# Sorted rows kept as two f16 halves, turned by a transposing DMA, with W1 of the next pair put between the halves of W2

**Profile.** How to read it: one execution, slowest core, us unless ns; L and a number is a source line. 1 busy time by engine, 2 the same in 40 slices (tenths; PEclk the granted TensorE clock), 3 DMA queues, 4 the chain that set the end, 5 groups by cost and what they waited for, 6 DMA issues and landing times. The chain is left out here.

```text
span 2212.8 us, 41830 instructions
## 1 busy us (share of the span) xinstructions
PE 1811.5 (82%) x9799; PEld 1315.8 (59%) x9802; DVE 1283.4 (58%) x2921; ACT 554.9 (25%) x1147; POOL 1282.5 (58%) x1252
## 2 busy tenths in 40 slices
PE   1870788888899999999999799999877068989997
PEld 1860455555555555565565577777755057877776
DVE  2889344444454545555555699999856034544543
ACT  0554111111111111111111222222155034444443
POOL 1311677777777777777777255555457654444444
PEclk9999999999999999999999899999999579999999
DMA  3405777777777777777777333333245967787777
GB/s 139 165 0 218 227 237 234 235 229 237 238 233 236 233 238 233 236 232 233 234 232 216 105 114 114 105 109 114 80 175 213 334 143 149 158 155 157 157 144 127
DMA packets 166729, 407.62 MB, mean 184 GB/s; under 512 B 22699, under 2 KB 26796, under 8 KB 166702
## 3 DMA queue, kind: packets, MB, share of 16 engines
q0 software_dynamic: 87264, 261.88, 45.1%
q1 hardware_dynamic: 66018, 119.79, 16.0%
q10 hardware_dynamic: 13420, 25.65, 3.1%
HBM read 300.80 MB, written 106.44 MB: 184 GB/s over the span
## 5 line engine op out<-in xcount | busy, mean ns | idle before, releaser
L1505 POOL DMA_INDIRECT gathered<-gather_table,src_now x784 | 748.4, 955 | 288.5 <-issue 276.4
L1539 PE MATMUL ps_sum<-gathered,one_hot 128*128 128x512 f16 x1952 | 458.6, 382 | 77.8 <-DMA gathered<-gather_table,src_now 34.8
L1625 DVE TENSOR_SCALAR one_hot<-iota,tile_start,dst_col 128x128 bf16 x976 | 246.4, 337 | 243.2 <-issue 243.2
L1539 PEld LDWEIGHTS ps_sum<-gathered,one_hot 128*128 x1952 | 175.6, 98 | 321.4 <-issue 138.6
L1613 DVE TENSOR_TENSOR acc<-acc,ps_sum x245 | 168.5, 688 | 238.4 <-PE ps_sum L1539 236.6
L855 POOL DMA_INDIRECT out<-y,row_tokens x116 | 182.1, 1570 | 206.6 <-DVE y L1024 160.8
L142 PE MATMUL ps_qv<-w_qkv_thi,xn_tlo 128*128 128x512 f32 x392 | 172.5, 440 | 0.0
L247 POOL TENSOR_TENSOR acc<-proj_t,g 128x512 f32 (+1 forms) x49 | 63.6, 1298 | 169.9 <-DVE g L365 169.9
L142 PE MATMUL ps_qv<-w_qkv_thi,xn_thi 128*128 128x512 f32 x392 | 155.1, 396 | 0.0
L142 PE MATMUL ps_qv<-w_qkv_tlo,xn_thi 128*128 128x512 f32 x392 | 155.0, 395 | 0.0
L132 PE MATMUL ps_x_e<-ident,rows 128*128 128x128 f32 x432 | 59.3, 282 | 90.4 <-DMA rows<-sorted_rows 90.1
(11 more groups left out here) (311 smaller groups left out, 4123.5 us busy)
## 6 DMA issues: line engine op xcount, KB each, us to landing
rows<-sorted_rows SPq DMA_DIRECT2D x55, 516.0 KB, 5.0
gathered<-gather_table,src_now POOLq DMA_INDIRECT x784, 3.8
q_rows<-q ACTq DMA_DIRECT2D x49, 256.0 KB, 3.8
proj_rows<-q_rows SPq DMA_DIRECT2D x49, 256.0 KB, 2.7
out<-acc SPq DMA_DIRECT2D x49, 256.0 KB, 2.1
x_rows_b<-in_x SPq DMA_DIRECT2D x48, 256.0 KB, 4.0
proj_t<-in_x SPq DMA_DIRECT2D x48, 256.0 KB, 2.9
acc<-in_x ACTq DMA_DIRECT2D x6, 1792.0 KB, 16.9
```

What stands on the lines that cost most here:

```text
L1505: pool.indirect_dma_start(ring[:, g, e, :, :].rearrange("p a d -> p (a d)"), None, table, bass.IndirectOffsetOnAxis(src_now[b][:, g * GE + ...
L1539: last = pe.matmul(ps_sum[:, half, :], one_hot[:, half, e, :], ring[:, g, e, part, :], start=e == 0 and part == 0, stop=e == GE - 1 and pa ...
L1625: last = dve.tensor_scalar(one_hot[:, half, e, :], iota[:, :], start, dst_col[:, bass.ds(at * GE + e, 1)], ALU.add, ALU.is_equal)
```

**Old kernel.**

- time, median of 3: 2215.91 us (2213.95 to 2216.63)
- the profiled execution: 2214.51 us, span 2212.8 us
- busy in the span: PE 82%, DVE 58%, POOL 58%, ACT 25%
- `rows<-sorted_rows`, 55 issues: 516.0 KB each, median 5.0 us from issue to landing
- `out<-y,row_tokens`, 106 issues from 1800 us on: median 5.4 us to landing
- turns of the rows on PE, L132, 432 in all: 59.3 us busy, 90.4 us idle before them, 90.1 of it waiting for `rows`
- 1720 to 1740 us, tail of the scatter: PE 0.00 us busy, DMA share 1.02, 369 GB/s
- 1680 to 1700 us, routing: of 20 us: PE 18.34, DVE 12.40, ACT 13.24, POOL 15.43, DMA share 0.54

**Task.**

```python
router_logits = jnp.einsum('bsd,de->bse', x, Wg)
top_logits, top_idx = jax.lax.top_k(router_logits, TOP_K)
top_w = jax.nn.softmax(top_logits, axis=-1)
...
for e in range(E):
    h = jax.nn.silu(xt @ W1[e]) @ W2[e]
    out = out + cw[:, e:e + 1] * h
```

**Modification.** The routing stage writes the row of 512 f32 as 1024 f16: a high half, 1024 times the normalised value rounded to f16, by ScalarE, and a low half, the remainder, by a new VectorE instruction for each tile. The experts stage views `sorted_rows` as f16 and loads each pair by a transposing DMA straight into the turned layout, with a second small DMA for the four columns. The turns on TensorE and the copy of the four columns are gone; ScalarE and VectorE convert the two halves to fp32r from SBUF. Loads run up to four pairs ahead, one at a time. The order on TensorE becomes: second half of W1, first half of W2, first half of W1 of the next pair, second half of W2.

```diff
+METAS = 8
+ROW_SCALE = 1024.0
+LOADED_AHEAD = 4
...
                         act.copy(xn_t[n][:, :, :].rearrange("p c n -> p (c n)"), ps_x[b][:, :]).then_inc(x_copied, 1)
-                        act.copy(acc[:, t, 0:D], xn[n][:, :]).then_inc(acc_set, 1)
+                        act.activation(acc[:, t, 0:D].bitcast(F16)[:, 0:D], xn[n][:, :], ACT.Copy, scale=ROW_SCALE
+                                       ).then_inc(hi_part_set, 1)
...
+                def low_part(k, n):
+                    t = k * CHUNK + n
+                    dve.wait_ge(hi_part_set, t + 1)
+                    settle(dve)
+                    halves = acc[:, t, 0:D].bitcast(F16)
+                    dve.scalar_tensor_tensor(halves[:, D:2 * D], xn[n][:, :], ROW_SCALE, halves[:, 0:D],
+                                             ALU.mult, ALU.subtract).then_inc(lo_part_set, 1)
+
                 def normalise(k, n):
                     t = k * CHUNK + n
-                    dve.wait_ge(acc_set, t + 1)
+                    dve.wait_ge(lo_part_set, t + 1)
                     dve.tensor_scalar(xn[n][:, :], acc[:, t, 0:D], mean[:, bass.ds(t, 1)], rstd[:, bass.ds(t, 1)],
                                       ALU.subtract, ALU.mult).then_inc(xn_set, 1)
...
+                def swap(k, n):
+                    low_part(k - 1, n)
+                    normalise(k, n)
...
+        sorted_halves = sorted_rows.bitcast(F16)
...
-        rows = sb("rows", [P, 2, DW], F32)
-        meta = sb("row_meta", [P, 4, 2, META], F32)
+        x_h = sb("x_halves", [P, 2, 2 * C, 2 * P], F16)
+        meta = sb("row_meta", [P, METAS, 2, META], F32)
...
-        x_t = [sb(f"x_t{m}", [P, C, 2 * P], F32R) for m in ("hi", "lo")]
+        x_t = [sb(f"x_t{m}", [P, 2, C, 2 * P], F32R) for m in ("hi", "lo")]
...
                 def load(pair):
                     row = sp.value_load(pair_row[0:1, bass.ds(pair, 1)], min_val=0, max_val=NEXP * REGION - 2 * P)
-                    sp.dma_start(rows[:, :, :], sorted_rows[bass.ds(row, 2 * P), :]
-                                 .rearrange("(t p) d -> p t d", p=P)).then_inc(rows_loaded, 16)
+                    place = bass.ds(pair % 2, 1) if not isinstance(pair, int) else slice(pair % 2, pair % 2 + 1)
+                    sp.dma_start_transpose(x_h[:, place, :, :].rearrange("p a c r -> p (a c) r"),
+                                           sorted_halves[bass.ds(row, 2 * P), 0:2 * D]).then_inc(x_loaded, 16)
+                    place = bass.ds(pair % METAS, 1) if not isinstance(pair, int) else slice(pair, pair + 1)
+                    sp.dma_start(meta[:, place, :, :].rearrange("p a t m -> p (a t) m"),
+                                 sorted_rows[bass.ds(row, 2 * P), D:DW].rearrange("(t p) m -> p t m", p=P)
+                                 ).then_inc(meta_loaded, 16)
 
                 load(0)
-                sp.wait_ge(x_turned, 2)
-                sp.wait_ge(meta_copied, 1)
-                settle(sp)
-                load(1)
-
-                def expert(e):
+                for pair in range(1, LOADED_AHEAD):
+                    sp.wait_ge(x_loaded, 16 * pair)
+                    sp.wait_ge(meta_loaded, 16 * pair)
+                    if pair >= 2:
+                        sp.wait_ge(x_hi_set, pair - 1)
+                        sp.wait_ge(x_lo_set, pair - 1)
+                    load(pair)
+
+                def expert(e, b, final):
...
                     with sp.Fori(first, end) as g:
-                        sp.wait_ge(x_turned, 2 * g + 4)
-                        settle(sp)
-                        sp.wait_ge(meta_copied, g + 2)
-                        settle(sp)
-                        load(g + 2)
-
-                with sp.Fori(0, NEXP // 2 - 1) as j:
-                    for b in (0, 1):
-                        sp.wait_ge(weights_lo_set, 4 * j + 2 * b + 2)
-                        settle(sp)
-                        for to, w in zip(raw, (w1, w2)):
-                            sp.dma_start(to[b][:, :, :], w[bass.ds(2 * j + b + 2, 1)].rearrange(
-                                "e (c p) f -> p (e c) f", p=P)).then_inc(raw_loaded[b], 16)
-                        expert(2 * j + b)
-                for e in (NEXP - 2, NEXP - 1):
-                    expert(e)
-                sp.wait_ge(rows_loaded, pairs_of(sp) * 16 + 32)
+                        for landed, each in ((x_loaded, 16), (meta_loaded, 16)):
+                            sp.wait_ge(landed, each * g + each * LOADED_AHEAD)
+                            settle(sp)
+                        for done in (x_hi_set, x_lo_set):
+                            sp.wait_ge(done, g + LOADED_AHEAD - 1)
+                            settle(sp)
+                        load(g + LOADED_AHEAD)
...
-                def turn_rows(g):
-                    pe.wait_ge(rows_loaded, 16 * g + 16)
+                def first_layer(g, f, b):
+                    if f == 0:
+                        pe.wait_ge(x_hi_set, g + 1)
+                        pe.wait_ge(x_lo_set, g + 1)
+                    now = bass.ds(g % 2, 1) if not isinstance(g, int) else slice(g % 2, g % 2 + 1)
+                    cols = slice(f * P, (f + 1) * P)
+                    for c in range(C):
+                        for k, m in ((1, 0), (0, 1), (0, 0)):
+                            last = pe.matmul(ps_h[f][:, 0:2 * P], w1_t[b][k][:, c, cols],
+                                             x_t[m][:, now, c, :].rearrange("p a r -> p (a r)"),
+                                             start=c == 0 and k == 1, stop=c == C - 1 and k + m == 0)
+                    last.then_inc(h_ready, 1)
+
+                def second_layer(g, f, b):
+                    pe.wait_ge(s_lo_set, FC * g + f + 1)
                     for n in (0, 1):
-                        turn(pe, ps_x[n], rows[:, n, :], ident[:, :]).then_inc(x_turned, 1)
-
-                def pair(g, b):
-                    pe.wait_ge(x_lo_set, 2 * g + 2)
-                    for f in range(FC):
-                        product(pe, ps_h[f][:, 0:2 * P], [w[:, :, f * P:(f + 1) * P] for w in w1_t[b]], x_t
-                                ).then_inc(h_ready, 1)
-                    turn_rows(g + 1)
-                    for f in range(FC):
-                        pe.wait_ge(s_lo_set, FC * g + f + 1)
-                        for n in (0, 1):
-                            if f == 0:
-                                pe.wait_ge(y_set[n], g + 1)
-                            for k, m in ((1, 0), (0, 1), (0, 0)):
-                                last = pe.matmul(ps_y[n][:, :], s_t[k][:, f, n * P:(n + 1) * P], w2_t[b][m][:, f, :],
-                                                 start=f == 0 and k == 1, stop=f == FC - 1 and k + m == 0)
-                            if f == FC - 1:
-                                last.then_inc(y_ready, 1)
-
-                turn_rows(0)
-                with pe.Fori(0, NEXP // 2) as j:
-                    for b in (0, 1):
-                        pe.wait_ge(weights_lo_set, 4 * j + 2 * b + 2)
+                        if f == 0:
+                            pe.wait_ge(y_set[n], g + 1)
+                        for k, m in ((1, 0), (0, 1), (0, 0)):
+                            last = pe.matmul(ps_y[n][:, :], s_t[k][:, f, n * P:(n + 1) * P], w2_t[b][m][:, f, :],
+                                             start=f == 0 and k == 1, stop=f == FC - 1 and k + m == 0)
+                        if f == FC - 1:
+                            last.then_inc(y_ready, 1)
+
+                def pair(g, b, following):
+                    first_layer(g, 1, b)
+                    second_layer(g, 0, b)
+                    first_layer(g + 1, 0, following)
+                    second_layer(g, 1, b)
+
+                def expert(e, b, final):
+                    first, end = pairs_of_expert(pe, e)
+                    with pe.Fori(first, last_pair_of_expert(pe, e)) as g:
+                        pair(g, b, b)
+                    if not final:
+                        pe.wait_ge(weights_lo_set, 2 * e + 4)
                         settle(pe)
-                        first, end = pairs_of_expert(pe, 2 * j + b)
-                        with pe.Fori(first, end) as g:
-                            pair(g, b)
-                        pe.matmul(ps_mark[0:2, 0:2], ident[:, 0:2], ident[:, 0:2], start=True, stop=True
-                                  ).then_inc(weights_used, 1)
+                    pair(last_pair_of_expert(pe, e), b, 1 - b)
+
+                pe.sem_inc(y_ready, 1)
+                pe.wait_ge(weights_lo_set, 2)
+                first_layer(0, 0, 0)
+                every_expert(pe, expert)
...
-                def high_x(g, n):
-                    act.wait_ge(x_turned, 2 * g + n + 1)
-                    act.copy(x_t[0][:, :, n * P:(n + 1) * P], ps_x[n][:, :].rearrange("p (c r) -> p c r", c=C)
-                             ).then_inc(x_hi_set, 1)
+                def high_x(g):
+                    act.wait_ge(x_loaded, 16 * g + 16)
```

(180 more changed lines are left out.)

1 line of the change is left out of this document (removed).

**Estimate beforehand.** The prediction took a load-to-load loop to bound the experts stage before and DMA after, at 7.2 us a pair. 2216 - 27 (experts) + 5 (routing) = 2194 us; it predicted 2192 us, range 2125 to 2275.

**Outcome.**

| | before | after |
|---|---|---|
| median | 2216.18 us (2213.95 to 2216.63, 4 runs) | 2235.85 us (2233.84 to 2238.42, 4 runs) |
| span of the profiled execution | 2212.8 us | 2236.7 us |

The account below looks back on a forecast made before the run.

Parts of the forecast that it names:

- What bounded the kernel before: Experts stage: no engine alone but a loop of 15.35 us advancing two pairs, 7.7 us a pair, TensorE's work 6.8 us.
- TensorE alone would allow about 5.9 us a pair: Experts stage: with the turn gone and silu and split hidden, TensorE's floor is about 5.9 us a pair.
- I expect about 7.2 us a pair, DMA-bound: Experts stage after the change: DMA sets the pace at about 7.2 us a pair, 53 x 0.5 = 27 us gained.
- 6.1 us of engine time a pair: Experts stage DMA: accumulating writes 4.1 us a pair plus loads with the weights 2.0 us, above TensorE's floor.
- 1 us for the transposing: Experts stage DMA: estimate of 1 us a pair more for the transposing load and 256 tiny column pieces together.
- one landing plus SyncE, 6.7 us from today's load: Experts stage loads: each waits for the one before to land, so the pace can't be below 6.7 us.
- The named way to the slow side: Experts stage: transposing load lands in 8 us, 9 us a pair, 69 us lost plus 5 in routing, 2290 us; slower 0.34.
- it only starts later, by seven such instructions, about 5 us.: Routing's end: the scatter, paced by GpSimd and DMA, starts later by seven VectorE instructions of about 0.68 us, about 5 us lost.

**Why the prediction was wrong.**

The forecast was 2192 us, a gain of 27 us in the experts stage against 5 us lost in routing. Measured were 2235.85 us, 20 us slower than before. Of the 46 us between forecast and measurement, as the traces have it, some 32 us are the pace of the experts stage (7.81 us a pair instead of 7.2), 6 us routing, and 8 us the two ends of the experts stage.

**The main cause.** The kernel is slower because the experts stage gained nothing while routing lost 9 to 11 us. In the experts stage one transposing load of 512 KB follows another, each only after the one before has landed. The issue holds SyncE for 3.2 us at the median (1.9 to 5.1), the landing of the small load of four columns (token, mark, gap) comes behind it, and then SyncE's waits and steps. Between 1830 and 2200 us the issue is 41% of the chain of waits, that landing 36%: 7.81 us a pair, against 7.72 us before. With a plain load of the same bytes in its place the pace was 6.79 us (2179 us), with the transposing load kept but two in flight 6.72 us (2177 us). Either way some 57 to 59 us come back, so both the length of the load and the rule of one at a time are needed for the pace of 7.81 us.

**What bounded the kernel before** was read rightly: a loop of load, columns, second product (W2), first product (W1) and turn (the transposes on TensorE) that advances two pairs in 15.35 us, 6.8 us of it on TensorE. The change did take TensorE out of that loop; no TensorE piece stands in the chain of after between 1830 and 2200 us.

**TensorE alone would allow about 5.9 us a pair** was about right: without the accumulating writes the pace was 6.10 us in one run, and the chain was W1 and W2 by halves, 1.4 us each.

**"I expect about 7.2 us a pair, DMA-bound"** is the step that failed, in size and in kind. It added up engine shares: 6.1 us of engine time a pair plus 1 us for the transposing. The share is no capacity: at a share of 0.96 the engines moved 152 GB/s, and with a second load in flight 174 GB/s at 1.08, with the same packets a pair. The limit was the chain of one load after another. The prediction had that term, "one landing plus SyncE, 6.7 us from today's load", but priced it by a plain load; it measured 7.8 us. In the new kernel the transposing load takes 5.6 us to landing beside the accumulating writes, with the columns later still. With those writes left out its median is 4.2 us. The Trainium skill, "Advanced Engine Details and Errata", section X-Bar Transpose (TRN2), says that such transfers are as fast as regular ones. By the medians the traces come near that: 4.2 us without the writes, where the first plain load of before landed in 3.8 us, and 5.6 against 5.0 us beside them. By the slowest loads from 1800 us on they do not, 10.3 against 6.1 us. What the swap of the kind of load was worth, 57 us, also holds the issue, 3.2 against 0.39 us.

**The named way to the slow side**, each load waiting for a slower one, was the right mechanism, but it was put at 9 us a pair and 2290 us; it came at 7.8 us.

**Routing: "it only starts later, by seven such instructions, about 5 us."** Measured with the routing part alone: 11.5 us between the medians (ratio 1.0061, interval 1.0042 to 1.0081), and a first row load 9.0 us later. The scatter's first issue moved by 3.5 us and its last by 6.0 us, so that part was about right. Missed was that eight fills of 1,032 KB each wait for the end of the routing arithmetic and drain together with the scatter. That end moved by 19 us, since 49 new VectorE instructions of 0.69 us made VectorE the busiest engine: 67.7 of 86 us until the last places, with TensorE at 61.4 us, where before it was 41.1 of 67 us, with TensorE at 56.9 us. DMA time that had been used stood half idle instead. That the later fills account for what the scatter's 6.0 us leave open is read from the traces; no run moves them alone.

**The rest.** The first results come 5.3 us later after the first load. One transposing load there took 14.1 us to land, beside the eight writes to pad rows; the second plain load of before took 7.4 us in the same place. With a plain load put back in the new kernel, the first result came 23.9 us after the first load, instead of 31.2 us; so by these traces this loss belongs to the transposing load. From last result to end that run took 10.2 us, against 12.1 us after and 9.4 us before; this part was not tested by itself.

Open: why the transposing loads got longer when the column loads were left out (pace 8.20 us, 2259 us). That run and the one with the columns loaded first (pace 7.66 us, 2229 us) show only that the column wait is not a separate term that can be taken off. That a load which no longer waits for it meets the writes instead is the likely reason, but not shown.

**What to carry to other kernels.**

When a change moves work from a compute engine to DMA, walk the new load from wait to issue to landing to the next wait, and divide by the number in flight; the busy share of the DMA engines does not say that they are full. A transfer must be priced beside the traffic it will meet, not alone. In a stage that ends when its DMA queues have drained, find every transfer of that drain and what releases it: arithmetic that gets longer can cost time where the last transfers wait for it.

**What the runs showed of the hardware.**

The issue of a transposing load is long and not constant: 1.9 to 5.1 us on SyncE for 512 KB after the change, up to 10.2 us with two in flight, median 3.2 us beside accumulating writes and 2.1 us without, against 0.38 us for a plain load. Such a load comes in small packets: without accumulating writes, from 1830 to 2110 us, 47 of them and their column loads account for nearly all of 109,417 packets of under 512 bytes, some 2,300 a pair. The DMA share as the profile counts it reached 1.08 over 330 us, so 1 is not its ceiling. The Trainium skill, "DMA: Bandwidth & Descriptors", section Latency and other measured facts, gives 261 GB/s for a transposing DMA with a non-contiguous middle dimension; by that figure 512 KB would take about 2.0 us, an estimate, while no single load here landed in less than 4.0 us from issue.
